# One-hot matrices and shares of a graph layer by wide operations, its totals as fp32r products

## The diff under test

Both one-hot matrices of a group come from one comparison of 256 columns with repeated operands, and so do the two shares that VectorE makes. `factor` is also kept in two fp32r parts of 4 columns each: the high by a copy on ScalarE, the low by a subtraction on VectorE. The totals become fp32r products with 8 columns, accumulated in an array of 8 per node tile (the memory of `g.scores`), and its two halves are added after the loop.

```diff
         parts = a.sb("g1_parts", [P, NT, 2, 2 * HEADS], F32R)
         node = a.sb("g1_node", [P, 4, 2, 2 * HEADS], F32R)
         factor = a.sb("g1_factor", [P, 4, GT, HEADS])
+        factor_parts = a.sb("g1_factor_parts", [P, 4, GT, 2 * HEADS], F32R)
         score = a.sb("g1_score", [P, GT, HEADS])
         share = a.sb("g1_share", [P, 2, HEADS, P])
         scaled_hi, scaled_lo = a.sb("g1_scaled_hi", [P, 2, D], F32R), a.sb("g1_scaled_lo", [P, 2, D], F32R)
@@ -1300,14 +1301,15 @@
         of_edge_bank = a.psum("g1_of_edge", [P, HALF])
         of_edge = of_edge_bank[:, 0:GT * 2 * HEADS].rearrange("p (q h) -> p q h", q=GT)
         sums, totals = a.psum("g1_sums", [P, 2, 2, HALF]), a.psum("g1_totals", [P, 2, HALF])
-        (parts_ready, goes_ready, turned_ready, comes_ready, node_ready, of_edge_ready, score_ready, factor_ready,
+        (parts_ready, factor_hi, factor_lo, goes_ready, turned_ready, comes_ready, node_ready, of_edge_ready, score_ready, factor_ready,
          share_v, share_a, scaled_ready, split_ready, added, v_done) = (
             a.sem(f"g1_{n}") for n in (
-                "parts_ready", "goes_ready", "turned_ready", "comes_ready", "node_ready", "of_edge_ready",
+                "parts_ready", "factor_hi", "factor_lo", "goes_ready", "turned_ready", "comes_ready", "node_ready", "of_edge_ready",
                 "score_ready", "factor_ready", "share_v", "share_a", "scaled_ready",
                 "split_ready", "added", "v_done"))
         flat = g.x_all[:].rearrange("p t d -> p (t d)")
-        totals_flat = g.sums[:].rearrange("p t h -> p (t h)")
+        total_parts = g.scores[:]
+        totals_flat = total_parts.rearrange("p t h -> p (t h)")
         parts_flat = parts[:].rearrange("p t a h -> p (t a h)")
 
         block = ctx.enter_context(nc.Block())
@@ -1352,6 +1354,8 @@
                         ins = s.activation(share[:, m, h, :], goes[:, k, 0, :].bitcast(F32), ACT.Copy,
                                            scale=factor[:, k, 0, h:h + 1])
                     ins.then_inc(share_a, 1)
+                    at_least(act, r.multiplied, it.i - 3)
+                    s.copy(factor_parts[:, k, :, 0:HEADS], factor[:, k]).then_inc(factor_hi, 1)
                 it = item(1)
                 if it:
                     k = it.buf(4)
@@ -1399,8 +1403,9 @@
                     for c in range(2):
                         t.matmul(sums[:, m, c, :], goes[:, k, 1, :], scaled_lo[:, m, c * HALF:(c + 1) * HALF],
                                  start=False, stop=True)
+                    pe.wait_ge(factor_lo, it.i + 1)
                     for q in range(GT):
-                        mm = t.matmul(totals[:, m, 0:HEADS], goes[:, k, q, :].bitcast(F32), factor[:, k, q, :],
+                        mm = t.matmul(totals[:, m, 0:2 * HEADS], goes[:, k, q, :], factor_parts[:, k, q, :],
                                       start=q == 0, stop=q == GT - 1)
                     mm.then_inc(r.multiplied, 1)
                 it = item(0)
@@ -1421,16 +1426,18 @@
             st.link(v.tensor_copy(parts[:, :, 0, :], g.scores[:]))
             v.tensor_tensor(parts[:, :, 1, :], g.scores[:], parts[:, :, 0, :].bitcast(F32),
                             ALU.subtract).then_inc(parts_ready, 1)
+            dve.wait_ge(parts_ready, 1)
+            v.memset(total_parts, 0.0)
 
             def body(item, b):
                 it = item(4)
                 if it:
                     m = it.buf(2)
                     tile = dve.value_load(g.ntile[0:1, bass.ds(it.i, 1)], min_val=0, max_val=NT - 1)
-                    to, tot = flat[:, bass.ds(tile * D, D)], totals_flat[:, bass.ds(tile * HEADS, HEADS)]
+                    to, tot = flat[:, bass.ds(tile * D, D)], totals_flat[:, bass.ds(tile * 2 * HEADS, 2 * HEADS)]
                     dve.wait_ge(r.multiplied, it.i + 1)
                     at_least(dve, added, it.i)
-                    v.tensor_tensor(tot, tot, totals[:, m, 0:HEADS], ALU.add)
+                    v.tensor_tensor(tot, tot, totals[:, m, 0:2 * HEADS], ALU.add)
                     v.tensor_tensor(to, to, sums[:, m].rearrange("p h n -> p (h n)"), ALU.add).then_inc(added, 1)
 
 
@@ -1444,15 +1451,13 @@
                 if new:
                     at_least(dve, r.multiplied, new.i - 3)
                     dve.sem_inc(r.pace, 1)
-                    v.tensor_scalar(goes[:, new.buf(4), 0, :], g.iota1[:], g.place[:, bass.ds(new.i * GT, 1)], None,
-                                    ALU.is_equal)
+                    v.tensor_tensor(goes[:, new.buf(4)], g.iota1[:].unsqueeze(1).to_broadcast([P, GT, P]),
+                                    g.place[:, bass.ds(new.i * GT, GT)].unsqueeze(2).to_broadcast([P, GT, P]),
+                                    ALU.is_equal).then_inc(goes_ready, 1)
                 if it:
                     dve.wait_ge(v_done, st.n)
                     st.done(v.scalar_tensor_tensor(out=flat_score, in0=flat_score, scalar=SLOPE, in1=flat_score,
                                                    op0=ALU.mult, op1=ALU.max))
-                if new:
-                    v.tensor_scalar(goes[:, new.buf(4), 1, :], g.iota1[:], g.place[:, bass.ds(new.i * GT + 1, 1)], None,
-                                    ALU.is_equal).then_inc(goes_ready, 1)
                 if it:
                     dve.wait_ge(v_done, st.n)
                     st.link(v.tensor_tensor(score[:], score[:], of_edge[:, :, 0:HEADS], ALU.subtract))
@@ -1462,10 +1467,9 @@
                     k, m = it.buf(4), it.buf(2)
                     dve.wait_ge(factor_ready, it.i + 1)
                     at_least(dve, r.multiplied, it.i - 1)
-                    for h in range(2):
-                        ins = v.tensor_scalar(share[:, m, h, :], goes[:, k, 0, :].bitcast(F32), factor[:, k, 0, h:h + 1],
-                                              None, ALU.mult)
-                    ins.then_inc(share_v, 1)
+                    v.tensor_tensor(share[:, m, 0:2, :], goes[:, k, 0, :].bitcast(F32).unsqueeze(1).to_broadcast([P, 2, P]),
+                                    factor[:, k, 0, 0:2].unsqueeze(2).to_broadcast([P, 2, P]),
+                                    ALU.mult).then_inc(share_v, 1)
                     dve.wait_ge(scaled_ready, it.i + 1)
                     for h in range(HEADS):
                         cols = slice(h * HF, (h + 1) * HF)
@@ -1474,7 +1478,12 @@
                                                      in1=scaled_hi[:, m, cols].bitcast(F32), op0=ALU.mult,
                                                      op1=ALU.subtract)
                     ins.then_inc(split_ready, 1)
+                    dve.wait_ge(factor_hi, it.i + 1)
+                    v.tensor_tensor(factor_parts[:, k, :, HEADS:2 * HEADS], factor[:, k],
+                                    factor_parts[:, k, :, 0:HEADS].bitcast(F32), ALU.subtract).then_inc(factor_lo, 1)
             in_steps(dve, NG, 4, body, st, 3, lead=2)
+            dve.wait_ge(added, NG)
+            v.tensor_tensor(g.sums[:], total_parts[:, :, 0:HEADS], total_parts[:, :, HEADS:2 * HEADS], ALU.add)
 
 
 def split_vector(v, low, whole, high, ready):
```

## The computation

```python
e = jax.nn.leaky_relu(el[src] + er[dst], NEG_SLOPE)
m = jax.ops.segment_max(e, dst, num_segments=N)
ex = jnp.exp(e - m[dst])
s = jax.ops.segment_sum(ex, dst, num_segments=N)
alpha = ex / s[dst]
out = jax.ops.segment_sum(alpha[:, :, None] * z[src], dst, num_segments=N)
```

## Baseline

| what | value |
|---|---|
| median time (3 runs, 3323.2 to 3327.97) | 3324.96 us |
| profiled execution: time, span | 3327.06 us, 3325.2 us |
| TensorE busy over the span | 2862.7 us (86%) |
| VectorE busy | 2527.9 us (76%) |
| ScalarE busy | 1554.6 us (47%) |
| GpSimd busy | 1649.0 us (50%) |
| four weight loads of the totals (L1403) in a group | 0.65 us together, 191 ns the median of one |
| totals' products (L1403) | 704 loads and 704 products, 4 columns each |

### One profiled run, no edit

One profiled execution on the slowest core, in us unless ns is written; L12 is line 12 of the kernel. 1 busy time (PEld: TensorE's weight loads), 2 busy tenths in 40 slices (PEclk: granted clock), 3 DMA queues, 4 the chain that ended last, 5 costly groups with the idle time before them and its releaser, 6 DMA issues. The chain is left out here.

```text
span 3325.2 us, 50656 instructions
## 1 busy us (share of the span) xinstructions
PE 2862.7 (86%) x13830; PEld 2233.3 (67%) x13830; DVE 2527.9 (76%) x5674; ACT 1554.6 (47%) x3033; POOL 1649.0 (50%) x1489
## 2 busy tenths in 40 slices
PE   2988949999997999998998899999998585499996
PEld 1777834444444779776776688888887574478786
DVE  6756859999997673277777899999999765467664
ACT  2544523333334525233343577777776331255553
POOL 2787516666664572577775344444443220033332
PEclk9999979999998995799999899999999797599999
DMA  4423269999993031011111677777777431499996
GB/s 146 121 74 81 81 218 350 348 350 351 346 346 103 1 127 51 21 21 26 24 22 27 201 260 260 262 260 260 261 261 237 152 146 71 164 282 281 283 286 172
DMA packets 218767, 609.65 MB, mean 183 GB/s; under 512 B 42044, under 2 KB 80307, under 8 KB 218495
## 3 DMA queue, kind: packets, MB, share of 16 engines
q0 software_dynamic: 135040, 429.23, 40.7%
q1 hardware_dynamic: 83582, 178.63, 15.5%
HBM read 522.69 MB, written 84.86 MB: 183 GB/s over the span
## 5 line engine op out<-in xcount | busy, mean ns | idle before, releaser
L629 POOL DMA_INDIRECT g_rows<-z_rows,edge_src x704 | 704.0, 1000 | 622.1 <-PE g_totals L1403 313.6
L1066 POOL DMA_INDIRECT shared<-el_rows,edge_src x352 | 337.1, 958 | 172.2 <-issue 107.0
L670 ACT ACTIVATE g_scaled_hi<-g_rows,edge_weight_sorted 128x1024 fp32r<-128x1024 f32 x176 | 202.7, 1152 | 369.9 <-DMA g_rows<-z_rows,edge_src 361.2
L684 PE MATMUL g_sums<-g_rows,g_share 128*128 128x512 f32 x704 | 332.5, 595 | 38.0 <-DMA g_rows<-z_rows,edge_src 38.0
L1396 PE MATMUL g_sums<-g_rows,g_share 128*128 128x256 f32 x1408 | 350.7, 392 | 0.0
L1348 ACT ACTIVATE g_scaled_hi<-g_rows,g_factor 128x256 fp32r<-128x256 f32 x704 | 299.9, 496 | 4.3 <-DMA g_rows<-z_rows,edge_src 2.1
L326 POOL DMA_INDIRECT edge_list<-payload,row_i x196 | 246.7, 1259 | 104.2 <-issue 57.9
L1472 DVE SCALAR_TENSOR_TENSOR g_scaled_lo<-g_rows,g_factor,g_scaled_hi 128x256 fp32r<-128x256 f32 x704 | 293.5, 479 | 1.3 <-ACT g_scaled_hi L1348 1.1
L1396 PEld LDWEIGHTS g_sums<-g_rows,g_share 128*128 128x128 f32 x1408 | 256.5, 192 | 28.2
L1251 DVE TENSOR_REDUCE t_largest<-t_masked 128x4 f32<-128x512 f32 x352 | 231.7, 685 | 50.9 <-PE t_masked L1133 44.7
L705 DVE SCALAR_TENSOR_TENSOR g_scaled_lo<-g_rows,edge_weight_sorted,g_scaled_hi 128x1024 fp32r<-128x1024 f32 x176 | 225.5, 1281 | 46.5 <-ACT g_scaled_hi L670 44.0
(11 more groups left out here) (390 smaller groups left out, 7809.4 us busy)
## 6 DMA issues: line engine op xcount, KB each, us to landing
e_raw<-in_L_ffn_rw_dram SPq DMA_DIRECT2D x56, 1024.0 KB, 6.9
g_rows<-z_rows,edge_src POOLq DMA_INDIRECT x704, 5.7
z_rows<-z_zout SPq DMA_DIRECT2D x20, 512.0 KB, 3.4
x_rows<-x_all SPq DMA_DIRECT2D x20, 512.0 KB, 2.6
z_rows<-t_zout SPq DMA_DIRECT2D x20, 512.0 KB, 2.7
s_x<-x_rows SPq DMA_DIRECT2D x20, 512.0 KB, 4.3
xn_rows<-s_rows SPq DMA_DIRECT2D x10, 1024.0 KB, 6.3
z_x<-in_x_dram SPq DMA_DIRECT2D x19, 512.0 KB, 3.8
```

The source lines that it names most:

```text
L629: pool.indirect_dma_start(out=r.rows[:, slot, :], out_offset=None, in_=table, in_offset=bass.IndirectOffsetOnAxis(ap=g.src[:, i * GT + q:i ...
L684: nc.tensor.matmul(sums[:, k, h, :], share[:, k, :], r.rows[:, k * GT, h * HALF:(h + 1) * HALF], start=True, stop=False)
L1066: pool.indirect_dma_start(out=g.edge_el[:, n, :], out_offset=None, in_=g.el, in_offset=bass.IndirectOffsetOnAxis(ap=g.src[:, n:n + 1], axi ...
```

## Forecast, written ahead of the run

It took VectorE and TensorE as both full, the larger sum setting the period. VectorE's +0.06, -0.06 and +0.07 us were written as net +0.06 a group, times 176 about +10 us: 3335 us, between 3306 and 3346.

## Measured

Run time stayed within half a per cent, up by 0.42%.

The kernel after takes 3336.32 us (median of 11 runs, 3330.72 to 3349.09) beside 3323.16 us before (12 runs, 3320.4 to 3328.48): a ratio of 1.0042, 95% interval 1.0029 to 1.0054, so 13 us slower. The profiled execution took 3334.77 us, its span 3333.0 us.

What follows compares the result with a forecast made beforehand.

Steps and rivals of the forecast that it cites:

- the subtraction for the factor's low part: On VectorE, for the low part of the totals' factor: claimed to add 0.07 us a group.
- the score chain: VectorE's steps up to the share: claimed to grow from 0.82 to 0.88 us a group, 0.06 more.
- the shares: VectorE's two shares made one wide operation: claimed to go from 0.40 to 0.34 us a group, 0.06 less.
- Neither engine waits for the other, so the larger sum decides: VectorE and TensorE in the changed stage, 99.1 and 99.3 of 100 us busy: period is the larger of two sums.
- a level start: Changed stage before: VectorE and TensorE both taken as full, 99.1 and 99.3 of 100 us, a group every 4.0 us.
- the 0.3 us that the prediction estimated: TensorE's totals, four weight loads and small products a group cut to two of each: claimed saving about 0.3 us.
- The prediction's way to the other side: Wide operations occupy less, VectorE's sum falls 0.1 us a group, ending at 3307 us; faster by over 0.2%: chance 0.23.

Runs made afterwards that it cites:

- the first four experiments: Against the kernel before: wide one-hot matrices alone 3332.25 us, wide share alone 3325.04, fp32r totals alone 3332.74, fp32r totals of the high part only 3318.45.

## Review

### Why the prediction was right

**The main cause.** The loop of this stage is paced by the slower of two engines, and the change moved work onto the one that had almost no time to spare. Before, TensorE and VectorE stood almost level: with TensorE relieved alone (totals as fp32r products of the factor's high part only, the low part left out, no work added to VectorE) the period fell from 4.024 only to 4.010 us, and with VectorE relieved alone (the wide share) it stayed at 4.023, and TensorE's starts kept the same rhythm (3.98 to 4.00 us in three turns of four, 4.13 in one). The change makes TensorE's work shorter and VectorE's longer, so VectorE sets the period: 4.092 us, 0.067 more, in 176 groups 11.8 of the 13.2 us that the median rose. The dearest part is the subtraction for the factor's low part, eight columns a group: with the whole fp32r totals and no wide operation the period was 4.102, and with the totals of the high part alone 4.010.

**The parts, in VectorE's time.** The prediction went by what VectorE's operations occupy, from start to next start: the score chain grows from 0.82 to 0.88 us, the shares shrink from 0.40 to 0.34, the subtraction adds 0.07. Measured from 4.010, VectorE's own period:

| part | predicted | measured | from |
|---|---|---|---|
| wide one-hot matrices | +0.06 | +0.065 | the kernel before with them alone, 4.075 |
| wide share | -0.06 | -0.074 | added to the high part only, 4.010 to 3.936 |
| subtraction for the low part | +0.07 | +0.092 | fp32r totals without a wide operation, 4.102 |
| sum | +0.07, written as +0.06 | +0.083 | 4.093 by sum; the kernel after has 4.092 |

The parts add up to within 0.001 us. So the reading by occupied time, not by duration, is what carried: the low part's subtraction lasts 0.15 us and occupies 0.08. The medians say the same less exactly: from the kernel with the high part only, the one-hot matrices cost 13.8 us, the share saves 11.7 and the subtraction costs 14.3, and less the 6.5 us by which that kernel is faster than the one before this makes +9.9 us, where +13.2 was measured.

Means of the time from an operation's start to the next one's, over 148 turns of each trace, show where each part lies. The wide share occupies 0.342 us where the two took 0.405, and the score's last step in front of it 0.080 where it took 0.091: 0.074 together. The subtraction occupies 0.077, the add of the totals, now eight columns, 0.073 where it took 0.068, and the score's last step 0.104 where it took 0.091; smaller shifts leave 0.092. The unread subtraction occupies 0.077 and the score's last step 0.102, of the 0.085 that it cost. So the row for the subtraction holds 0.005 us of the wider add, and what the prediction left out is mostly the score's last step.

**Neither engine waits for the other, so the larger sum decides.** The prediction said this, and the rule held, but the start was not level: TensorE's period stood 0.014 us above VectorE's, and that much of VectorE's new work was free. 0.083 - 0.014 gives 0.069, and the period rose by 0.067. The nearness of the number is in part luck. The three terms of the prediction add up to 0.07 us, or 12 us a kernel, where it wrote 0.06 and 10; it undersized the subtraction by 0.02 and the share's saving by 0.014, and it counted from a level start. These errors offset one another, so that 0.07 came out beside 0.067, and +10 us beside 11.8 by periods and 13.2 by medians.

**Why widening the one-hot matrices loses.** One operation of 256 columns occupies 0.34 us where two of 128 occupied 0.40. But the two had stood between dependent steps of the score, and each step can start only about 0.19 us after the one before it. With the second matrix gone from there, 0.12 us stand empty where 0.06 are saved: 0.82 us up to the share became 0.88. The wide share has no such place to lose and gains. The Trainium skill, "Vector Engine (DVE) Microarchitecture Reference", 5.2 Measured stream behaviour on trn2, gives about 75 ns an instruction after overlap and 1.04 ns a column, measured on integer streams, which makes, as an estimate, 0.34 us for 256 columns, 0.08 for eight and 1.14 for 1024. The fp32 operations in the traces here occupy 0.34, 0.07 to 0.08, and 1.13.

**TensorE's gain was given away.** Two weight loads and two products fewer save less than the 0.3 us that the prediction estimated: from the first load of the totals to the next load of the turned matrix it was 0.56 us (2203.47 to 2204.03) and is 0.35 (2201.41 to 2201.76 in a turn without a wait), so 0.21 in these turns. In the period at least 0.088 of it is real: with the totals of the high part only and the wide share the loop ran at 3.936, where TensorE had held it at 4.024. With the low part nothing of it reaches the end, since TensorE then waits for VectorE's one-hot matrices: 117 times for 30.9 us in 640 with the fp32r totals and no wide operation. In the kernel after, the wait goes by ScalarE: its exponential waits for VectorE's score (156 times, 81.7 us), the copy of the turned matrix stands behind it, and TensorE waits for that copy 54.4 us where it waited 45.7.

**The prediction's way to the other side** was that the wide operations occupy less than its 0.34 us, so that VectorE's sum falls by 0.1 us a group and the kernel ends at 3307. They occupy what it estimated: 0.335 and 0.345 us in the kernel after, as means. A kernel did reach 3306.21 us, but with the wide share only, narrow one-hot matrices and no low part.

**A rival that the prediction did not name, that the factor's new route costs by its waits, fell.** A subtraction of the same size that nobody reads or waits for gave a period of 4.095, the real one, also beside narrow one-hot matrices and shares, 4.102. ScalarE's extra copy costs nothing that shows: with it and without the subtraction the kernel was faster than before.

**What stays open.** Why the score's last step occupies 0.01 us more when a subtraction runs beside narrow operations (0.084 for 0.080 in the kernel after, with the wide share), and why one turn in four takes TensorE 0.14 us longer, was not traced. Each period is that of one execution, and for the kernels with the subtraction beside narrow operations the medians rose by only 7.7 and 7.8 us where the periods say 12.5 and 13.7. The stage's first groups differ between executions: the profiled execution after has a stage only 7.7 us longer (713.3 to 705.6). Its first 16 periods took 66.1 us where those before took 68.2; TensorE's granted clock was 0.96 to 1.00 (2.4 GHz) from 1856 us on, and before it was 0.50 (1.2 GHz) until 1864, which fits but was not tested. What TensorE's period would be by itself in the kernel after was not measured.

### What to carry to other kernels

Where two engines are both full, find out which one holds the period before trading work between them: relieving one alone and then the other took two runs here and showed a distance of 0.014 us in 4. So relieving TensorE alone gave 0.014 us a group, while one eight-column operation on VectorE cost about 14 us a kernel. Cost an operation by what it occupies, from its start to the next start, and look where it stands: an operation between two dependent steps hides their latency, and merging it into another can lose more than the merge saves (here 0.12 us for 0.06). A tiny operation of eight columns is as dear as a quarter of one with 256, so a precision split that needs one per turn is better tried on an engine with room, which no run here did.

### What the runs showed that was not expected

- The wide share alone changed nothing (3325.04 us beside 3324.91), and with the high-part totals it gave 12 us (3318.45 to 3306.21). A part that is neutral alone can be worth most of a change.
- VectorE showed no wait of its own in the kernel before, nor with the wide share, though in the latter it had 0.09 us a group to spare (4.023 less the 3.936 that it reached with TensorE relieved): ordinary turns took 3.94 us and one turn in four about 4.26 (adds of the totals at 2209.21 and 2213.47). The slack collects in one turn, as small stretches between its operations, so a list of waits without VectorE doesn't prove that VectorE holds the period.
- Executions of one kernel spread widely: those of the kernel after over 18 us (3330.72 to 3349.09), and 32 of the kernel before, run beside the first four experiments, over 17.6 (3316.61 to 3334.19). The periods of single traces gave parts that add up to within 0.001 us a group, while the intervals of the medians are 7 to 9 us wide; how far a period repeats from one execution to the next was not measured.
